# A graph, mixing and expert layer on one core: fp32r queries, a ring of 36 steps, and a late stage regrouped

## The chip, the cores and the metric

The kernel runs on one NeuronCore of a Trainium2 chip. The metric is the device time of one execution in microseconds (us). Three timed runs of the kernel before gave 1132.15, 1137.81 and 1140.00 us; their median, 1137.81 us, is what the change is held against.

## What is computed

One layer takes x (3125 nodes, 256 features) and 53,125 edges sorted by their destination. It has three parts. The reference, cut to what matters:

```python
xn = layernorm(x)
# gnn: 8 heads of 32; softmax over the edges of each destination node
q, k, v = split((xn @ W_qkv + b_qkv).reshape(N, 8, 96))
scores = einsum(k[src], q[dst]) * 32 ** -0.5
probs = segment_softmax(scores, dst)
message = segment_sum(v[src] * probs, dst)
gnn = concat([xn, message]) @ W_out + b_out
# mix: linear attention without a softmax, q @ (k.T @ v / N) @ Wfc.T
x = x + gnn + mix(xn)
# ffn: top-1 routing over 8 experts of capacity ceil(1.25 N / 8) = 489
h = layernorm(x); probs = softmax(h @ gate_w + gate_b); idx = argmax(probs)
y = relu(h[expert rows] @ w1 + b1) @ w2 + b2, scaled by the chosen probability
x = x + y
```

## The kernel before

The program has three blocks with a barrier of all engines between them.

**project_stage** (L199 on). For each of 25 tiles of 128 nodes TensorE computes q, k and v. The keys and values go to a table in HBM (`kv_tab`). The queries stay in SBUF as three bf16 parts whose sum is the fp32 value (`q3`): ScalarE writes the first (L477), VectorE the remainder `q_rest` (L648), and GpSimd splits that into two more (L376, L378).

**edge_stage** (L773 on). The edges are cut into 440 steps of up to 128 edges that never cross a tile of 128 destination nodes. Four steps make a batch (`BS = 4`, 110 batches), four batches a chunk (16 steps, 28 chunks), over which the softmax runs. Every engine walks the same list, `over(eng, body)`, with `first` the number of the batch; the place of a batch within its chunk is called phase 0 to 3 here (`first % BC`). In body `first`:

- GpSimd gathers the 128 rows of k and v of each step with an indirect DMA (L878) into a ring of 40 steps (`RING`, ten batches). It waits until the batch that held the slot has been weighted.
- VectorE builds the one-hot matrix of the destination of each edge, `hotT` in bf16 (L1021), from `rel_wide`, which SyncE loads chunk by chunk; multiplies keys and expanded queries (L1103) and sums by head (L1111); in phases 0 and 1 it does the softmax of the chunk before; and it weights the values of the batch six behind (`LAG`, L1040).
- TensorE in body `first` first adds up four steps of batch `first - 7` (`add_up`: L1213 adds one step into a PSUM bank, L1217 clears the flags of a bank for the next tile), between them transposes a one-hot matrix (L1208), in phases 0 and 1 does small products of the softmax, and last expands the queries of batch `first + 1` (`expand`, L1162): per step three matmuls, `hotT` of 128 x 128 against each part of `q3`, 256 columns. In phase 3 it loads the next 16 table words just ahead of the expansion.
- ScalarE copies a finished tile's bank out of PSUM at each step (`flush`, L964; each flush waits for the one before it and for `summed`, and TensorE's L1217 of step m waits for flush m - 1), and then prepares the next batch: L954 copies the transposed one-hot matrix, L958 the probabilities. In phase 1 it also makes the rise of the running maximum (L938, L940) ahead of the flushes.

**late_stage** (L1356 on). A loop of 25 tiles: GpSimd divides a tile of message by the softmax sum (`message`, L1551), TensorE transposes it (L1936), ScalarE and VectorE split it into two fp32r parts (L1634, L1737), TensorE computes the output in two groups of matmuls (L1966 and L1972 from xn, L1984 from the message), VectorE adds it to x and takes statistics (L1753, L1758). Between these TensorE runs products whose result nobody reads (`stay_busy`, L1954). Tiles are routed to experts in six groups (`ENDS = [5, 10, 15, 19, 22, NB]`): for a group that ends at tile b, VectorE runs `to_logits`, `to_choice` and `to_rows` in iterations b+2, b+3 and b+5, GpSimd makes 1/std (`roots`, L1559 and L1561) in b+3, ScalarE normalises one tile per iteration with two passes (L1646, L1649), TensorE counts tokens (`count`, L1947 and L1948) at the end of iteration b+4, and GpSimd scatters rows to the experts' buffers (L1568), one tile per iteration from b+8. After all 25 tiles have been scattered, eight experts follow, 48 matmuls of 490 columns and 96 of 256 columns in fp32r each (L2013).

## Time and profile before

| | us |
|---|---|
| median of 3 runs | 1137.81 |
| lowest and highest | 1132.15, 1140.00 |
| the profiled execution, its own time | 1138.17 |
| its span, first to last instruction | 1136.4 |
| PE busy in the span | 966.4 |
| DVE busy | 789.5 |
| POOL busy | 623.3 |
| ACT busy | 480.2 |

The profiled execution took 1138.17 us, 1.8 us more than its span and 0.4 us more than the median. PE is TensorE, DVE VectorE, ACT ScalarE, POOL GpSimd. The span falls into the projection (to 155 us), the edge stage (155 to 816), the tile loop of the late stage (817 to 904), the routing of the last tiles (to 926) and the experts. Busy shares are averages over these; which engine holds a stage up is seen only in the stage.

### The profile page before, as it was taken

The numbers are of one execution on the slowest core, as the hardware profiler recorded it, in microseconds if no ns is written. First come the engines' busy times: TensorE is split into PE (matmuls) and PEld (weight loads), VectorE is DVE, ScalarE is ACT, GpSimd is POOL, SyncE is SP. The second block draws the span as 40 slices with busy tenths as digits, with TensorE's granted clock in tenths as the row PEclk, the third lists the DMA queues.
The fourth block names the chain that finished last, engine by engine and source line by source line (L and its number), as shares of the span: only waits on it lengthen the run. The fifth ranks groups of instructions, "written<-read, shape, count | busy, mean of one in ns | idle before, by whom it ended". The sixth has DMA issues, their size and how long they took to land. (4 is left out here: it accounts for less than half of the span.)

```text
span 1136.4 us, 22680 instructions
## 1 busy us (share of the span) xinstructions
PE 966.4 (85%) x5840; PEld 714.4 (63%) x5840; DVE 789.5 (69%) x1582; ACT 480.2 (42%) x1195; POOL 623.3 (55%) x653
## 2 busy tenths in 40 slices
PE   3888938888989888988989889888899739999995
PEld 2665715566656665665666656656577518888885
DVE  4436325888878887888787878885256737887784
ACT  1322301444444444444343434444413347776672
POOL 4522346777777777777777777750124542222332
PEclk9999968999999999999998999998699959999998
DMA  6443587777777777777777777750167322554430
GB/s 208 151 105 128 173 254 205 217 217 209 222 215 215 217 227 213 214 213 225 214 213 218 222 214 212 218 155 1 51 190 238 120 95 82 134 151 131 121 81 2
DMA packets 94392, 195.69 MB, mean 172 GB/s; under 512 B 18501, under 2 KB 49919, under 8 KB 94276
## 3 DMA queue, kind: packets, MB, share of 16 engines
q0 software_dynamic: 41200, 120.02, 37.8%
q1 hardware_dynamic: 50522, 71.83, 19.7%
q10 hardware_dynamic: 2554, 2.38, 0.6%
q8 instruction: 62, 1.02, 0.4%
q14 instruction: 54, 0.44, 0.1%
HBM read 169.28 MB, written 28.66 MB: 174 GB/s over the span
## 5 line engine op out<-in xcount | busy, mean ns | idle before, releaser
L878 POOL DMA_INDIRECT kv<-kv_tab,src_step x440 | 465.7, 1058 | 150.0 <-issue 133.1
L964 ACT ACTIVATE xacc<-ps_acc x441 | 172.4, 391 | 326.1 <-PE ps_acc L1217 234.1
L1213 PE MATMUL ps_acc<-weighted,hot 128*128 128x264 f32 x880 | 300.3, 449 | 9.5 <-DVE ps_acc L1033 2.4
L1162 PE MATMUL ps_q<-q,hotT 128*128 x1320 | 193.8, 290 | 68.4 <-issue 30.1
L1162 PEld LDWEIGHTS ps_q<-q,hotT 128*128 128x128 bf16 x1320 | 127.3, 100 | 117.0 <-issue 77.9
L1213 PEld LDWEIGHTS ps_acc<-weighted,hot 128*128 128x128 f32 x880 | 141.3, 202 | 58.8 <-issue 38.5
L1103 DVE TENSOR_TENSOR prod<-kv,ps_q 128x1024 f32<-128x1024 f32 x110 | 133.8, 1216 | 30.4 <-issue 14.9
L1040 DVE TENSOR_TENSOR weighted<-kv,probs 128x1024 f32<-128x1024 f32 x110 | 133.9, 1217 | 16.4 <-PE ps_acc L1217 8.5
L1624 POOL DMA_INDIRECT out_dram<-yb,token x32 | 53.1, 1658 | 153.1 <-DVE yb L1900 152.8
L1111 DVE TENSOR_REDUCE scores<-prod 128x32 f32<-128x1024 f32 x110 | 133.2, 1211 | 2.9
L1217 PE MATMUL ps_acc<-ident 128*128 128x2 bf16 x440 | 74.9, 170 | 1.7 <-ACT xacc L964 0.9
L2013 PE MATMUL ps_y<-w_hi,hid_hi 128*128 128x256 f32 x256 | 72.7, 284 | 0.3 <-DVE w_lo L1876 0.3
L1217 PEld LDWEIGHTS ps_acc<-ident 128*128 128x128 bf16 x440 | 44.3, 101 | 44.4 <-issue 28.1
L2013 PE MATMUL ps_y<-w_hi,hid_lo 128*128 128x256 f32 x256 | 72.1, 281 | 0.0
L2013 PE MATMUL ps_y<-w_lo,hid_hi 128*128 128x256 f32 x256 | 72.0, 281 | 0.0
L713 PE MATMUL ps_qkv<-w_part,xnT_now 128*128 128x384 f32 x300 | 69.4, 368 | 0.0
L954 ACT ACTIVATE hot<-ps_hot 128x512 f32<-128x512 bf16 x110 | 65.3, 594 | 1.8 <-PE ps_acc L1217 1.0
L1908 DVE TENSOR_TENSOR hid_lo<-hid,hid_hi 128x512 fp32r<-128x512 f32 x64 | 44.1, 689 | 23.0 <-ACT hid_hi L1712 23.0
L1056 DVE TENSOR_TENSOR_SCAN fwd<-pen,ps_acc 128x128 f32<-128x128 bf16 x28 | 11.8, 421 | 65.8 <-PE ps_acc L1172 65.8
L713 PEld LDWEIGHTS ps_qkv<-w_part,xnT_now 128*128 128x128 f32 x300 | 53.3, 199 | 4.6 <-issue 4.6
L2013 PE MATMUL ps_h<-xbT_hi,w_hi 128*128 128x490 f32 x128 | 52.9, 413 | 2.1 <-DVE xbT_lo L1864 2.1
L1710 ACT ACTIVATE hid<-ps_h,b1T 128x489 f32<-128x489 f32 x64 | 43.0, 672 | 19.0 <-PE ps_h L2013 15.4
(318 smaller groups left out, 1606.2 us busy)
## 6 DMA issues: line engine op xcount, KB each, us to landing
w_raw<-in_L_ffn_w_dram SPq DMA_DIRECT2D x16, 1024.0 KB, 5.4
rel_wide<-rel_rows SPq DMA_DIRECT2D x28, 512.0 KB, 5.8
kv<-kv_tab,src_step POOLq DMA_INDIRECT x440, 3.9
xnT_rows<-xnT_now SPq DMA_DIRECT2D x25, 256.0 KB, 2.3
kv_tab<-kv SPq DMA_DIRECT2D x25, 256.0 KB, 2.1
hid_hi<-xnT_rows SPq DMA_DIRECT2D x25, 256.0 KB, 3.5
x_buf<-kv SPq DMA_DIRECT2D x8, 520.0 KB, 7.5
xb<-x_buf SPq DMA_DIRECT2D x8, 520.0 KB, 5.2
```

The lines of the kernel that those rows point to most:

```text
L713: pe.matmul(ps_qkv[:, n % 2, a, 0:W3], xnT_now[:, n % 3, x_part * KD + k, :], w_parts[w_part][:, k, a * W3:(a + 1) * W3], start=(x_part + ...
L878: pool.indirect_dma_start(kv[:, BS * g % RING + m, :], None, kv_tab, bass.IndirectOffsetOnAxis(ap=t["src_step"][:, column:column + 1], axi ...
L954: act.activation(hot[:, g % 2, :], turned_hot, ACT.Copy).then_inc(hot_ready, 1)
L964: act.activation(t["acc"][:, tile, :], ps_acc[:, bank, 0:W], ACT.Copy).then_inc(flushed, 1)
L1040: dve.tensor_tensor(weighted[:, g % 2, :, :].rearrange("p s (h c) -> p s h c", c=DH + 1)[:, :, :, 0:DH], values(ring(g)), probs[:, g // BC ...
L1103: dve.tensor_tensor(by_head(prod[:, :, :]), keys(ring(g)), by_head(ps_q[:, :, :]), ALU.mult)\
L1111: dve.tensor_reduce(scores[:, g // BC % 2, g % BC * BS * H:(g % BC + 1) * BS * H] .rearrange("p (s h) -> p s h", h=H), by_head(prod[:, :, ...
L1162: last = pe.matmul(ps_q[:, m, :], hotT[:, g % HOTS, m * P:(m + 1) * P], t["q3"][:, bass.ds((steps[m] >> 4) + part * D, D)], start=(part == ...
L1213: pe.matmul(ps_acc[:, bass.ds(bank, 1), 0:W], hot[:, (at.first - SUM) % 2, m * P:(m + 1) * P], weighted[:, (at.first - SUM) % 2, m, :], st ...
L1217: pe.matmul(ps_acc[:, bass.ds(fresh, 1), W:W + 2], t["ident16"][:, :], t["ident16"][:, 0:2], start=True, stop=True, skip_group_check=True) ...
L1624: pool.indirect_dma_start(out, bass.IndirectOffsetOnAxis(ap=token[:, e % 2, q:q + 1], axis=0), yb[:, e % 2, q, :], None, bounds_check=N - ...
L2013: last = pe.matmul(out_ps, a, b, start=(n == 0), stop=(n == len(passes) - 1))
```

## The change

Projection and edge stage:

- The queries are kept as two fp32r parts (`q2`) instead of three bf16 parts. VectorE writes the second part itself; the two operations of GpSimd per tile are gone.
- `expand` multiplies each step's one-hot matrix with two parts, 8 matmuls of 256 columns per batch instead of 12. The one-hot matrix must be fp32r too, so ScalarE copies `hotT` (bf16, 128 x 512) into a new single buffer `hotR` (`copy_one_hot`). That copy of batch `first + 1` stands near the head of ScalarE's body `first`, ahead of the rise and the flushes, and waits for `q_ready` of batch `first` (the matmuls that read the one buffer).
- The ring has 36 steps instead of 40, nine batches. `rel_wide` is loaded batch by batch (110 loads of 128 KB for 28 of 512 KB). Some small tiles share room.

Late stage:

- Five groups instead of six (`ENDS = [6, 11, 16, 21, NB]`).
- ScalarE normalises in one pass, scale and bias together. `minus_mean` is mean times 1/std now and is made after `rooted`.
- `exponentials` moves from b+2 to b+3, `roots` from b+3 to b+4, `count` from the end of iteration b+4 to the middle of b+5. GpSimd may scatter two tiles per iteration.
- One filling product per tile instead of three.
- At the end, `to_rows` of the fourth group stands directly ahead of the phases of the last.

```diff
-RING = 40
+RING = 36
...
-                    for m in range(BS):
-                        for part in range(3):
-                            last = pe.matmul(ps_q[:, m, :], hotT[:, g % HOTS, m * P:(m + 1) * P],
-                                             t["q3"][:, bass.ds((steps[m] >> 4) + part * D, D)],
-                                             start=(part == 0), stop=(part == 2))
+                    for m in range(BS):
+                        for part in range(2):
+                            last = pe.matmul(ps_q[:, m, :], hotR[:, 0, m * P:(m + 1) * P],
+                                             t["q2"][:, bass.ds((steps[m] >> 4) + part * D, D)],
+                                             start=(part == 0), stop=(part == 1))
...
+                def copy_one_hot(g):
+                    act.wait_ge(hotT_ready, g + 1)
+                    if g >= 1:
+                        act.wait_ge(q_ready, g)
+                    act.activation(hotR[:, 0, :], hotT[:, g % HOTS, :], ACT.Copy).then_inc(hotR_ready, 1)
...
                     if first in mixes and first < SUM:
                         mixes[first]()
+                    if first + 1 < BATCHES:
+                        copy_one_hot(first + 1)
...
-    ENDS = [5, 10, 15, 19, 22, NB]
+    ENDS = [6, 11, 16, 21, NB]
...
-                    act.activation(h[:, n, 0:D], x1[:, n, :], ACT.Identity, bias=minus_mean[:, n:n + 1]).then_inc(h_ready, 1)
                     act.wait_ge(rooted, 3 + 2 * g)
-                    act.wait_ge(h_ready, 2 * n + 1)
-                    act.activation(h[:, n, 0:D], h[:, n, 0:D], ACT.Copy, scale=rstd[:, n:n + 1]).then_inc(h_ready, 1)
+                    act.activation(h[:, n, 0:D], x1[:, n, :], ACT.Identity, bias=minus_mean[:, n:n + 1],
+                                   scale=rstd[:, n:n + 1]).then_inc(h_ready, 1)
...
-                    stay_busy(1)
+                    g = group_that_ended(n, 5)
+                    if g is not None:
+                        if g == 0:
+                            pe.wait_ge(b1_ready, 1)
+                        count(g)
                     if n + 1 < NB:
                         turn(n + 1)
-                    stay_busy(2)
+                    stay_busy(1)
```

ScalarE's queue at the head of a body of phase 1, before (`hot` and `weighted` close the body ahead; `rise` is L938, the L964 rows are the first flush):

```order
L954 ACTIVATE hot<-ps_hot 128x512 [waits summed,hot_turned]
L958 ACTIVATE weighted<-probs 128x32 [waits probs_ready]
L938 ACTIVATE rise<-run_f,run_b 8x1 [waits climbed,run_done]
L940 ACTIVATE rises<-ident,rise 8x8 [waits rise_ready]
L964 REGISTER_ALU [waits flushed,summed]
L964 ISA
L964 REGISTER_ALU
L964 ACTIVATE xacc<-ps_acc 128x264
```

and now:

```order
L944 ACTIVATE hot<-ps_hot 128x512 [waits summed,hot_turned]
L954 ACTIVATE weighted<-xacc 128x32 [waits probs_ready]
L950 ACTIVATE hotR<-hotT 128x512 [waits q_ready,hotT_ready]
L928 ACTIVATE rise<-run_f,run_b 8x1 [waits climbed,run_done]
L930 ACTIVATE rises<-ident,rise 8x8 [waits rise_ready]
L960 REGISTER_ALU [waits flushed,summed]
L960 ISA
L960 REGISTER_ALU
L960 ACTIVATE xacc<-ps_acc 128x264
```

The copy into `hotR`, with a wait for TensorE, now stands ahead of the rise and of the first flush.

TensorE's queue in the late stage around the count of the first group, before (L1966 opens a tile, L1936 transposes the next tile's message, L1954 are the filling products, L1984 closes the tile):

```order
L1984 MATMUL ps_y<-hid_lo 128x264 x5
L1947 MATMUL ps_s<-chosen,upper 128x40 [waits ready,counted,b1_ready]
L1948 MATMUL ps_s<-chosen,ones 128x40
L1966 MATMUL ps_y<-hid_lo,hid_hi 128x272 [waits evac2,tile_in2]
L1966 MATMUL ps_y<-hid_lo,hid_hi 128x272 x5
L1972 MATMUL ps_y<-hid_lo 128x264 x2
L1954 MATMUL ps_h<-ident 128x512
L1936 MATMUL ps_T<-ident,xb 128x128 [waits msgT_low,msg_ready]
L1936 MATMUL ps_T<-ident,xb 128x128
L1954 MATMUL ps_h<-ident 128x512 x2
L1984 MATMUL ps_y<-hid_lo 128x264 [waits msgT_low]
```

and now:

```order
L1976 MATMUL ps_y<-hid_lo,hid_hi 128x272 [waits evac2,tile_in4]
L1976 MATMUL ps_y<-hid_lo,hid_hi 128x272 x5
L1982 MATMUL ps_y<-hid_lo 128x264 x2
L1957 MATMUL ps_s<-chosen,upper 128x48 [waits ready,counted,b1_ready]
L1958 MATMUL ps_s<-chosen,ones 128x48
L1946 MATMUL ps_T<-ident,xb 128x128 [waits msgT_low,msg_ready]
L1946 MATMUL ps_T<-ident,xb 128x128
L1964 MATMUL ps_h<-ident 128x512
L1998 MATMUL ps_y<-hid_lo 128x264 [waits msgT_low]
```

The count has moved from between two tiles to the middle of a tile, and two of three filling products are gone.

GpSimd's queue where the first scatters stand, before (L1551 is `message`, L1559 and L1561 are `roots`, L1568 a scatter):

```order
L1551 TENSOR_TENSOR xb<-xacc,rden 128x256 [waits turned2] x5
L1559 TENSOR_SCALAR var_eps<-mv 128x5 [waits aggregated]
L1561 TENSOR_TENSOR rstd<-var_eps,minus_half 128x5 [waits rooted2]
L1568 DMA x_buf<-h,to_row 4096x260 [waits ready,routed,h_ready]
L1551 TENSOR_TENSOR xb<-xacc,rden 128x256 [waits turned2]
```

and now:

```order
L1552 TENSOR_TENSOR xb<-xacc,rden 128x256 [waits turned2] x4
L1569 DMA x_buf<-h,to_row 4096x260 [waits ready,routed,h_ready] x2
L1552 TENSOR_TENSOR xb<-xacc,rden 128x256 [waits turned2]
L1560 TENSOR_SCALAR var_eps<-mv 128x5 [waits aggregated]
L1562 TENSOR_TENSOR rstd<-var_eps,minus_half 128x5 [waits rooted2]
L1569 DMA x_buf<-h,to_row 4096x260 [waits ready,routed,h_ready] x2
L1552 TENSOR_TENSOR xb<-xacc,rden 128x256 [waits turned2]
```

Four scatters and the roots of a group now stand between three messages, where one scatter stood between two.

## Rows read from the trace of the kernel before

**Rows 1.** Groups of instructions in 300 to 600 us (line, engine, operation; busy, mean ns; idle before).
```profile
L878 POOL DMA_INDIRECT kv<-kv_tab,src_step x220 | 233.7, 1062 | 67.0 <-issue 67.0
...
L1162 PE MATMUL ps_q<-q,hotT 128*128 x648 | 94.2, 287 | 23.0 <-issue 16.8 <-DVE hotT L1021 3.7 <-DVE prod L1103 1.7
...
L954 ACT ACTIVATE hot<-ps_hot 128x512 f32<-128x512 bf16 x53 | 31.5, 594 | 0.0
```
**Rows 2.** Chunks of the edge stage, first and last of 25 (length; busy by engine; clock; DMA).
```profile
208.77:230.40 21.63, 19.10 (x126) 13.21 (x126) 18.24 (x28) 9.72 (x29) 17.06 (x16) 1.00 0.70 206
...
746.65:769.10 22.45, 20.01 (x127) 14.18 (x128) 18.33 (x28) 9.81 (x29) 9.87 (x9) 0.94 0.42 124
```
**Rows 3.** Timeline of POOL, a long gather (start, duration).
```profile
422.37 1.99 POOL L878 DMA_INDIRECT kv<-kv_tab,src_step  x1 [0.30 <-issue]
```
**Rows 4.** Timeline of DVE at the same time.
```profile
422.33 1.22 DVE L1040 TENSOR_TENSOR weighted<-kv,probs 128x1024 f32<-128x1024 f32 x1
```
**Rows 5.** Timeline of PE: two expansions, and an add_up of phase 1.
```profile
406.47 1.76 PE L1162 MATMUL ps_q<-q,hotT 128*128 x12 [1.72 <-issue]
...
412.34 1.48 PE L1162 MATMUL ps_q<-q,hotT 128*128 x12
413.66 0.61 PE L1213 MATMUL ps_acc<-weighted,hot 128*128 128x264 f32 x2
...
416.13 0.17 PE L1217 MATMUL ps_acc<-ident 128*128 128x2 bf16 x1
```
**Rows 6.** Timeline of ACT in the same body: rise and first flush.
```profile
412.14 0.28 ACT L938 ACTIVATE rise<-run_f,run_b 8x1 f32<-8x1 f32 x1
...
412.78 0.39 ACT L964 ACTIVATE xacc<-ps_acc  x1
```
**Rows 7.** Timeline near the end of the edge stage: an add_up with a late flush.
```profile
778.09 0.71 PE L1213 MATMUL ps_acc<-weighted,hot 128*128 128x264 f32 x2
...
778.96 0.39 ACT L964 ACTIVATE xacc<-ps_acc  x1
...
781.23 0.17 PE L1217 MATMUL ps_acc<-ident 128*128 128x2 bf16 x1
```
**Rows 8.** Timeline of PE in an expert: fp32r matmuls of 256 columns.
```profile
1019.17 0.29 PE L2013 MATMUL ps_y<-w_hi,hid_hi 128*128 128x256 f32 x1
1019.29 0.28 PE L2013 MATMUL ps_y<-w_lo,hid_hi 128*128 128x256 f32 x1
```
**Rows 9.** Timeline in the second body of the edge stage: expansion beside a copy.
```profile
171.07 1.48 PE L1162 MATMUL ps_q<-q,hotT 128*128 x12
171.17 0.60 ACT L910 ACTIVATE weighted<-ps_acc 128x512 f32<-128x512 f32 x1 [3.79 <-PE ps_acc L1235]
```
**Rows 10.** The chain that ended last, in two tiles of the late loop.
```profile
837.45 0.43 PE ps_h L1954 x2
...
840.35 0.43 PE ps_h L1954 x2
```
**Rows 11.** Waits of PE in 819 to 905 us (total, times, longest).
```profile
PE ps_s L1947 <- DVE chosen L1800: 4.1, 3, 1.8
```
**Rows 12.** Timeline of POOL in the late loop: one over the root, a message.
```profile
877.47 1.20 POOL L1561 TENSOR_TENSOR rstd<-var_eps,minus_half 128x5 f32<-128x5 f32 x1
...
895.81 0.62 POOL L1551 TENSOR_TENSOR xb<-xacc,rden 128x256 f32<-128x256 f32 x1
```
**Rows 13.** Timeline of DVE: last tile taken out; last group's choice and rows.
```profile
904.21 0.42 DVE L1753 TENSOR_TENSOR xacc<-x_last,ps_y 128x256 f32<-128x256 f32 x1 [1.87 <-PE ps_y L1984]
...
916.73 0.18 DVE L1792 TENSOR_REDUCE total<-ex 128x3 f32<-128x24 f32 x1 [0.29 <-ACT ex L1640]
...
919.69 0.16 DVE L1825 SCALAR_TENSOR_TENSOR to_row<-missed,row_f 128x3 int32<-128x3 f32 x1
```
**Rows 14.** Timeline of POOL: the last two scatters.
```profile
923.05 0.97 POOL L1568 DMA_INDIRECT x_buf<-h,to_row  x1 [0.30 <-issue]
924.33 0.97 POOL L1568 DMA_INDIRECT x_buf<-h,to_row  x1 [0.30 <-issue]
```

More of the change, by code:

```diff
@@ L1007, in body @@
                         mixes[first]()
+                copy_one_hot(0)
                 over(act, body)
@@ L1598, in _ @@
                     allowed = max((b for a, b in GROUPS if b + 8 <= n), default=0)
-                    if sent < allowed:
-                        scatter(sent)
-                        sent += 1
+                    for _ in range(2):
+                        if sent < allowed:
+                            scatter(sent)
+                            sent += 1
                 pool.memset(hid[:, :, CAP:CAP_ROWS], 0.0).then_inc(pad_zero, 1)
-                for g, (a, b) in enumerate(GROUPS):
-                    if NB - 3 <= b < NB:
-                        roots(g)
+                late = [g for g, (a, b) in enumerate(GROUPS) if b + 4 >= NB]
+                for g in late[:-1]:
+                    roots(g)
                 while sent < GROUPS[-2][0]:
@@ L1610, in _ @@
                 pool.memset(hid_hi[:, :, CAP:CAP_ROWS].bitcast(F32), 0.0).then_inc(pad_zero, 1)
-                roots(len(GROUPS) - 1)
+                roots(late[-1])
                 while sent < NB:
@@ L1855, in _ @@
                     aggregate(n)
-                for g, (a, b) in enumerate(GROUPS):
+                last = len(GROUPS) - 1
+                for g, (a, b) in enumerate(GROUPS[:-1]):
                     for phase, later in ((to_logits, 2), (to_choice, 3), (to_rows, 5)):
-                        if b + later >= NB:
+                        if b + later >= NB and (phase is not to_rows or g < last - 1):
                             phase(g)
+                to_rows(last - 1)
+                to_logits(last)
+                to_choice(last)
+                to_rows(last)
                 def split_rows(e):
```

105 lines of the change are left out of this document (47 added, 58 removed).

## The prediction, made before the changed kernel ran

> **What bounds the kernel now.** I read the time by stage first, then for each stage the groups, the chain of waits and the timeline. The projection (to 155 us) ends in a wait for DMAs, and its PE is full; GpSimd's two split operations per tile wait for VectorE there, so taking them away frees nothing that anybody waits for: 0.
>
> The edge stage is 25 even chunks of 16 steps and a ramp at either end. The first of them takes 21.63 us, the last 22.45, and from 208.77 to 769.10 they average 560.33 / 25 = 22.41 us [rows 2]. Two paces lie close together there. The first is GpSimd's: 220 gathers are busy 233.7 us and idle 67.0 between, so one takes 1.367 us, 16 take 21.9 [rows 1]. A gather takes 0.95 us when alone; one that began 0.04 us after VectorE began its weighting took 1.99 [rows 3, 4]; with 0.30 between gathers, a mean of 1.367 for 1.25 is about one such meeting a batch. The second is the loop of TensorE, ScalarE and VectorE, with PE busy 19 to 20 us of a chunk [rows 2]. GpSimd hardly ever waits for the ring, and in the later chunks it is up to three batches ahead. So the loop sets the pace, by 0.5 us a chunk, and **no saving on TensorE can bring the stage more than 25 x (22.41 - 21.9) = 13 us**; the changed kernel keeps the 440 gathers and the weighting that delays them.
>
> The late loop is TensorE end to end: two filling groups of neighbouring tiles stand 2.90 us apart on the chain that ended last [rows 10]. Only 4.1 us of its PE waits go to VectorE's choice [rows 11]. The last tile is out at 904.21 [rows 13], and then GpSimd scatters until 925.30 [rows 14] while everybody waits. The experts behind that are untouched.
>
> **The expansion.** Twelve matmuls take 1.48 us, 1.76 in the slower case [rows 5], one alone 0.287 [rows 1]: a pace of (1.48 - 0.28) / 11 = 0.11 to 0.135. In fp32r with 256 columns the pace is 0.12 [rows 8]. So eight instead of twelve save 4 x 0.12 = 0.5 us a batch, 2.0 a chunk, 55 us over 110 batches if nothing else moved. Matmuls of fp32r with weights read through a register do not occur before; the bounds are 0.11 and 0.22 (their weights not hidden, see below).
>
> The Trainium skill has a rule against this: TensorE: Matmul & The Clock Gate, section Weight-path perf modes, has the fast weight load off for FP32 inputs, so that a load costs more than in bf16. If loads could not hide behind matmuls and a pair took twice the bf16 pace of 0.11, eight would last 1.8 us, the whole saving would be gone and the stage some 50 us slower than by the sum. The experts' matmuls each load new fp32r weights too and still start 0.12 us apart [rows 8], so the trace denies that this binds, and the sum goes by the row.
>
> **The copy on ScalarE.** A 128 x 512 copy costs 0.594 us [rows 1]; from SBUF I take 0.6. ScalarE has room, but it is in order, and the copy waits for the end of the expansion, just where `add_up` begins, with the flushes behind it. TensorE's clears each wait for a flush. What a late flush costs is in the trace: in [rows 7] the first flush came 0.87 us after the add_up began, and the last clear stood at 781.23 - 778.96 = 2.27 after that flush. In [rows 5, 6] the first flush was early (412.78 against 413.66), and the last clear came 2.47 after the start. So a first flush later than 0.2 us after the start is paid in full. By phase:
> - phase 0: other products stand before the add_up, the copy fits: 0.
> - phase 1: the copy starts some 0.4 us after the add_up's start (the expansion's tail and a semaphore), takes 0.52 until the next starts, and the rise, which now stands behind it, 0.64 (412.14 to 412.78 [rows 6]). First flush at 1.56, last clear at 1.56 + 2.27 = 3.83 for 2.47: 1.35 us.
> - phase 2: 0.65 + 2.27 = 2.9: 0.45 us.
> - phase 3: the table load of ScalarE stands ahead as well, about 0.77 + 2.27 = 3.0, for some 2.8 now: 0.2 us.
>
> That is 2.0 us a chunk: **what the four matmuls give, the flush chain takes back, and the 25 chunks change by 0**. The ends: 13 us gained if the copy hides (GpSimd's pace then binds), 13 lost at 0.5 more per chunk. In the first four batches the expansion ran beside ScalarE's copy of the mix product [rows 9]; now it waits for that and for `hotR`, 1.2 us less the 0.5 saved, each: +0 to +3, I take +1, since the gathers are awaited there too. Ring of 36: GpSimd may still be three batches (16 us) ahead, and four gathers need 5.5 and land 4 later by the same pace: 0. The smaller `rel_wide` loads have four batches to land: 0.
>
> **The clock.** A chunk with the granted clock at 1.00 takes 21.63 us, one at 0.94 takes 22.45 [rows 2]: part of the latter ran at 1.2 GHz, behind the stop for the table load (1.72 us idle [rows 5]). By the same view, whose first and last rows stand there, 9 of the 25 are free of it. With fewer matmuls and longer waits for flushes more may fall: all nine would cost 9 x 0.8 = 7 us. I take +2.
>
> **The late loop.** Three fillers last 0.64 us of a tile's 2.90 (two stand at 0.43 [rows 10]); two fewer give 0.43, the period becomes 2.47, 25 x 0.43 = 10.8 us. The count now stands half a tile later, and the 4.1 us of waits [rows 11] go: 14.9 in sum. What is late next: VectorE's phases fit into iterations of 2.47 with at most 0.5 to spare or lacking per group: 1 us. GpSimd must fit four scatters (1.2 each with gaps), roots (1.5 with its first part) and the message (0.62) [rows 12] between messages that TensorE awaits 2 x 2.47 apart: 1.2 x 4 + 1.5 + 0.62 x 2 = 7.5 against 4.9, less the lead of one message: about 1.5 us late for each of two groups, 3 us. VectorE's normal work and the one-pass normalising, off the path, add nothing. The loop gains 14.9 - 4 = 11 (bounds 6 and 15).
>
> **The routing of the last tiles.** Now GpSimd ends 925.30 - 904.21 = 21.1 us after the last tile is taken out. Afterwards: VectorE still has the choice of the fourth group and its rows, which take about 919.85 - 916.73 = 3.1 for both [rows 13], two statistics and 1 us of lag: rows known at 5.3. Then nine scatters at 1.28 (924.33 - 923.05 [rows 14]) back to back, 11.5 us, the last group's rows being known by 10.6, before its turn. End at 17: **4 us gained** (2 to 5).
>
> **Sum.** Projection 0, ramp +1, chunks 0, clock +2, loop -11, last tiles -4: -12, which against the profiled execution's 1138.2 gives 1126.2; that execution stands 0.4 above the median of the runs. I say 1126.
>
> **The rivals.**
> - *The flush chain and the clock* (the other side). If the last clear costs 0.5 us more per chunk than I count, because VectorE's weighting waits for the later probabilities too, and each chunk then spends 0.8 more at 1.2 GHz in the longer holes: 25 x 1.3 = 32 us lost, less 15 in the late stage: 1138 + 32 - 15 + 1 = 1156. It decides from 0.6 us a chunk up. For it: the path through phase 1 runs over ScalarE twice, and every second chunk is on the edge already. Against: PE stays busy some 18 of 22.4 us. The Trainium skill (the same page, section Why this matters for your kernels) asks for no idle gaps between bursts of matmuls, as the clock falls after them; that would speak for this rival, and the lower clock behind the table load agrees. 14 in 100.
> - *The copy hides.* If ScalarE's copy is shorter or the flushes catch up, the loop outruns GpSimd, whose 21.9 us bind: 13 us less, 1112. For it: ScalarE is busy under 10 of 22 us. Against: order, not load, makes the wait. 18 in 100.
> - *The late loop finds a new bound.* With fillers gone its phases and GpSimd's double scatters eat 8 of the 11 us: 1134. 22 in 100.
>
> **Chances.** My forecast 46 in 100, with a range of its own of 1119 to 1131. A measurement of this kernel can tell about 1%, 11.4 us, from no change: 1126.4 and 1149.2 are the marks. The forecast's case lies half below 1126.4 (0.25 of 0.46), the hidden copy wholly (0.18), of the late bound 0.05: faster 0.48. Slower by over 1% is most of the first rival, 0.10. The rest 0.42. The range takes in the hidden copy and the late bound and part of the first rival: 1110 to 1146.
>
> **What would show it.** In the trace after: expansions of x8 in 1.0 to 1.2 us; the copy into `hotR` at about 0.6 us; in phase 1 the first flush 1.3 to 1.7 us after the add_up begins and the last clear 3.6 to 4.0; chunks of 22.0 to 22.8 us; 16 gathers in 21.9. In the late loop 2.4 to 2.5 us between neighbours' fillers, waits of TensorE for messages near the paired scatters, and from the last tile to the last scatter's end 17 us. Chunks at 21.9 would show the copy hidden; chunks above 23.2 with a clock under 0.90 the first rival; a loop above 78 us the third.

## The result, and the profile after

The changed kernel took 1150.31 us (median of 20 runs, 1140.14 to 1158.97), the kernel before 1133.09 us beside it (20 runs): a ratio of 1.0139 with a 95% interval of 1.0111 to 1.0166 (the quotient of the two medians is 1.0152, inside it). It is 1.4% slower. I had forecast 1126 with a range of 1110 to 1146. One of the 20 runs of the changed kernel, and the profiled execution of e2 below, fell into a slower state at a lower clock and are left out of the ratios. The profiled execution has a span of 1155.0 us, 18.6 more than before; it took 1156.8 us, 6.5 above the median.

By stage: the first gather begins at 158.00 (before 154.81), the first softmax sweep at 199.43 (187.79), the last sweep at 822.88 (789.36); the last tile of the late loop is out at 925.46 (904.21), and the last scatter ends at 942.18 (925.30 [rows 14]). So the edge stage ends 33.5 us later: 3.2 are a later first gather, 8.4 the ramp from there to the first sweep, 21.4 the 25 chunks. 15 of the 33.5 come back behind it.

Stretches of the changed kernel: the 25 chunks together, the first bodies of the edge stage, a chunk of the quick kind, one of the slow kind (length; busy by engine; granted clock; DMA).

```profile
219.70:801.45 581.75, 491.57 (x2751) 353.87 (x2750) 460.57 (x701) 307.68 (x826) 409.66 (x401) 0.92 0.71 204
165.00:185.00 20.00, 17.16 (x48) 9.63 (x47) 8.30 (x9) 2.43 (x6) 15.13 (x17) 0.59 0.81 227
336.63:358.93 22.30, 18.54 (x111) 13.49 (x112) 18.31 (x29) 12.49 (x34) 16.34 (x17) 0.98 0.74 214
449.99:476.56 26.57, 22.54 (x111) 16.89 (x112) 18.52 (x29) 12.52 (x34) 17.24 (x19) 0.76 0.68 196
```

The same two stretches of the kernel before, all 25 chunks and the first bodies:

```profile
208.77:769.10 560.33, 497.51 (x3151) 344.42 (x3152) 459.40 (x700) 245.45 (x725) 426.67 (x401) 0.96 0.73 212
165.00:185.00 20.00, 17.39 (x93) 11.32 (x91) 9.46 (x13) 2.78 (x8) 15.23 (x16) 0.98 0.79 235
```

A chunk takes 581.75 / 25 = 23.27 us on average, where it took 22.41. TensorE has 400 matmuls less to do and is busy 6 us less, yet the stretch is 21.4 us longer. The clock is 0.92 for 0.96. In the first bodies it is 0.59 for 0.98: in 20 us there TensorE got through 48 matmuls for 93. (The change needs four fewer per body, and its first gather came 3.2 us later, so the two stretches are not quite the same work.)

Timeline of the changed kernel (start, duration; in brackets the idle time before and what ended it): the start of a phase 0, just after the stop for the table load, then phase 1 of the same chunk.

```profile
498.73 1.11 PE L1214 MATMUL ps_acc<-weighted,hot 128*128 128x264 f32 x2
...
503.72 1.20 PE L1163 MATMUL ps_q<-q,hotR 128*128 x8
...
504.76 0.60 PE L1214 MATMUL ps_acc<-weighted,hot 128*128 128x264 f32 x2
505.01 0.63 ACT L950 ACTIVATE hotR<-hotT 128x512 fp32r<-128x512 bf16 x1 [1.37 <-PE ps_q L1163]
505.55 0.28 ACT L928 ACTIVATE rise<-run_f,run_b 8x1 f32<-8x1 f32 x1
506.19 0.39 ACT L960 ACTIVATE xacc<-ps_acc  x1
506.93 0.17 PE L1218 MATMUL ps_acc<-ident 128*128 128x2 bf16 x1 [1.01 <-ACT xacc L960]
506.94 0.39 ACT L960 ACTIVATE xacc<-ps_acc  x1 [0.35 <-ACT xacc L960]
...
508.44 0.17 PE L1218 MATMUL ps_acc<-ident 128*128 128x2 bf16 x1
```

The copy starts 0.25 us after the add_up, the rise waits behind it, the first flush comes 1.43 us after the add_up's start and the last clear 3.68 after it. In [rows 5, 6] the last clear stood 2.47 after it. TensorE's second clear waits 1.01 us for the flush, and between one flush and the next ScalarE is idle for 0.35 us. At 498.73 two products take 1.11 us where two took 0.71 [rows 7]: this is the 1.2 GHz level, behind the stop for the table load.

Timeline of the changed kernel in the first bodies: copy of the mix product, copy into `hotR`, expansion.

```profile
176.69 0.60 ACT L900 ACTIVATE weighted<-ps_acc 128x512 f32<-128x512 f32 x1 [7.56 <-PE ps_acc L1236]
177.18 0.62 ACT L950 ACTIVATE hotR<-hotT 128x512 fp32r<-128x512 bf16 x1
...
177.96 2.07 PE L1163 MATMUL ps_q<-q,hotR 128*128 x8 [1.31 <-ACT hotR L950]
```

In [rows 9] the expansion ran beside the copy of the mix product. Now TensorE stands for 1.31 us while ScalarE makes two copies, and the eight matmuls take 2.07 us, the slow level again.

Waits of the changed kernel in 250 to 760 us (total, times, longest):

```profile
ACT hotR L950 <- PE ps_q L1163: 111.3, 87, 3.1
...
POOL kv L870 <- DVE weighted L1039: 49.1, 28, 3.8
...
DVE weighted L1039 <- ACT xacc L972: 25.5, 22, 2.1
...
PE ps_acc L1218 <- ACT xacc L960: 22.2, 25, 1.0
```

GpSimd now waits for the ring because the loop is late. TensorE's 25 waits for a flush and VectorE's 22 for the probabilities (1.3 us in two waits before) are about one of each a chunk: what stands behind the copy in phase 1.

The late stage of the changed kernel: two neighbours' filling products, the last tile taken out, the last scatter.

```profile
870.59 0.38 PE L1964 MATMUL ps_h<-ident 128*128 128x512 bf16 x1
...
873.11 0.38 PE L1964 MATMUL ps_h<-ident 128*128 128x512 bf16 x1
...
925.46 0.41 DVE L1757 TENSOR_TENSOR xacc<-x_last,ps_y 128x256 f32<-128x256 f32 x1
...
941.20 0.98 POOL L1569 DMA_INDIRECT x_buf<-h,to_row  x1 [0.30 <-issue]
```

Tiles are 2.52 us apart, and the last scatter ends 942.18 - 925.46 = 16.7 us after the last tile.

### The profile page after: what moved, and what is told of

The parts are those of the page before. It is cut to its first block and busy times, and to the rows that moved or that the text cites. A ratio compares the mean times of both kernels' runs of the same rounds, so it can differ in the third digit from the quotient of the medians.

```text
span 1155.0 us, 21508 instructions
## 1 busy us (share of the span) xinstructions
PE 958.5 (83%) x5348; PEld 728.6 (63%) x5348; DVE 781.3 (68%) x1554; ACT 537.7 (47%) x1279; POOL 573.0 (50%) x601
## 3 DMA queue, kind: packets, MB, share of 16 engines
q0 software_dynamic: 41200, 120.02, 37.1%
## 5 line engine op out<-in xcount | busy, mean ns | idle before, releaser
L870 POOL DMA_INDIRECT kv<-kv_tab,src_step x440 | 447.8, 1018 | 282.7 <-issue 218.7
L1214 PE MATMUL ps_acc<-weighted,hot 128*128 128x264 f32 x880 | 312.9, 470 | 5.4 <-DVE ps_acc L1032 2.3
L1163 PE MATMUL ps_q<-q,hotR 128*128 x880 | 151.8, 319 | 71.2 <-issue 44.3
L1214 PEld LDWEIGHTS ps_acc<-weighted,hot 128*128 128x128 f32 x880 | 148.2, 211 | 53.5 <-issue 25.4
L1163 PEld LDWEIGHTS ps_q<-q,hotR 128*128 128x128 f32 x880 | 128.2, 203 | 80.5 <-issue 78.6
L1039 DVE TENSOR_TENSOR weighted<-kv,xacc 128x1024 f32<-128x1024 f32 x110 | 134.2, 1220 | 44.9 <-ACT xacc L972 35.6
L950 ACT ACTIVATE hotR<-hotT 128x512 fp32r<-128x512 bf16 x110 | 69.2, 629 | 153.6 <-PE ps_q L1163 137.2
L1626 POOL DMA_INDIRECT out_dram<-yb,token x32 | 52.9, 1653 | 155.0 <-DVE yb L1910 153.3
L1218 PE MATMUL ps_acc<-ident 128*128 128x2 bf16 x440 | 77.0, 175 | 33.2 <-ACT xacc L960 26.2
L703 PE MATMUL ps_qkv<-w_part,xnT_now 128*128 128x384 f32 x300 | 72.1, 380 | 0.0
L703 PEld LDWEIGHTS ps_qkv<-w_part,xnT_now 128*128 128x128 f32 x300 | 55.9, 208 | 4.8 <-issue 4.8
```

The source lines that it names most:

```text
L703: pe.matmul(ps_qkv[:, n % 2, a, 0:W3], xnT_now[:, n % 3, x_part * KD + k, :], w_parts[w_part][:, k, a * W3:(a + 1) * W3], start=(x_part + ...
L870: pool.indirect_dma_start(kv[:, BS * g % RING + m, :], None, kv_tab, bass.IndirectOffsetOnAxis(ap=t["src_step"][:, column:column + 1], axi ...
L950: act.activation(hotR[:, 0, :], hotT[:, g % HOTS, :], ACT.Copy).then_inc(hotR_ready, 1)
L1039: dve.tensor_tensor(weighted[:, g % 2, :, :].rearrange("p s (h c) -> p s h c", c=DH + 1)[:, :, :, 0:DH], values(ring(g)), probs[:, g // BC ...
L1163: last = pe.matmul(ps_q[:, m, :], hotR[:, 0, m * P:(m + 1) * P], t["q2"][:, bass.ds((steps[m] >> 4) + part * D, D)], start=(part == 0), st ...
L1214: pe.matmul(ps_acc[:, bass.ds(bank, 1), 0:W], hot[:, (at.first - SUM) % 2, m * P:(m + 1) * P], weighted[:, (at.first - SUM) % 2, m, :], st ...
```

## The experiments

Fourteen kernels, each timed in five rounds (e9 in three) beside the kernel before on the same chip (1132.3 to 1135.3 us). "Chunk" is the mean of the 25 chunks, "ramp" the time from the first gather to the first sweep, both from the run's own profile. A profile is one execution and can lie off the median: 1156.8 us for the change, 1138.2 for the kernel before, 1133.0 for e3, 1179.6 for e2. The edge stage of the kernel before, unaltered in e1, e11 and e14, has chunks of 22.17 to 22.41 and ramps of 32.6 to 35.0 in four profiles, so that much is scatter.

| run | us | ratio to before, 95% | chunk | ramp |
|---|---|---|---|---|
| before | 1133.1 | | 22.41 | 33.0 |
| the change | 1150.3 | 1.0139 (1.0111 to 1.0166) | 23.27 | 41.4 |
| e1 late stage only | 1117.4 | 0.9867 (0.9836 to 0.9897) | 22.17 | 32.6 |
| e2 edge stage only | 1166.3 | 1.0267 (1.0236 to 1.0298) | 23.39 | 42.4 |
| e3 copy ahead of the mix | 1139.3 | 1.0033 (1.0003 to 1.0063) | 22.94 | 31.3 |
| e4 two bf16 parts | 1128.6 | 0.9955 (0.9929 to 0.998) | 22.18 | 32.3 |
| e5 copy after first flush | 1113.1 | 0.9802 (0.9756 to 0.9848) | 22.03 | 33.2 |
| e6 halves between flushes | 1114.2 | 0.9839 (0.9798 to 0.988) | 21.98 | 31.3 |
| e7 copy of 8 columns | 1128.2 | 0.995 (0.9922 to 0.9977) | 22.33 | 37.2 |
| e8 ring of 36, small loads | 1132.0 | 0.9987 (0.996 to 1.0014) | 22.07 | 35.0 |
| e9 one operand | 1087.2 | 0.9592 (0.9554 to 0.9631) | 20.79 | 32.1 |
| e10 fillers ahead of the table | 1129.8 | 0.996 (0.9932 to 0.9988) | 22.31 | 41.0 |
| e11 one filler, rest as before | 1142.3 | 1.0071 (1.0036 to 1.0106) | 22.38 | 33.6 |
| e12 probabilities in PSUM | 1061.8 | 0.9339 (0.9305 to 0.9373) | 19.99 | 37.1 |
| e13 after flush, and fillers | 1112.0 | 0.9774 (0.9729 to 0.9819) | 21.96 | 37.2 |
| e14 late stage, three fillers | 1126.8 | 0.9903 (0.9868 to 0.9938) | 22.26 | 35.0 |

### The two halves: e1 and e2

The edit of e1 puts `late_stage` of the change into the kernel before, that of e2 the reverse.

> Projection and edge stage of the kernel before, late stage of the changed kernel. The two profiles put the loss in the edge stage (last sweep 33.5 us later) and a gain behind it (the span is only 18.6 us longer). Theory A (the two halves add up, late stage gains 15 us): 1133 - 15 = 1118 us, ratio 0.987. Theory B (part of the late gain is only slack that the later edge stage gave, such as weights loaded by then): the gain is under 8 us, 1125 us or more.

> Projection and edge stage of the changed kernel, late stage of the kernel before. Theory A (the halves add up): 1150 + 15 = 1165 us, ratio 1.028 to before. Theory B (the halves interact): under 1155.

The late stage gives 1.3% (15 us), the edge stage costs 2.7% (30 us), and the sum of the two is the change. Theory A of both. The whole error of my forecast lies in the edge stage.

### The ramp: e3

```diff
-                    if first in mixes and first < SUM:
-                        mixes[first]()
-                    if first + 1 < BATCHES:
+                    if first < SUM:
                         copy_one_hot(first + 1)
+                        if first in mixes:
+                            mixes[first]()
+                    elif first + 1 < BATCHES:
+                        copy_one_hot(first + 1)
```

> The changed kernel, with the copy into hotR ahead of the copies of the mix products in the first bodies (before body 7), so that an expansion runs beside the copy of the product as it did before. Theory A (the ramp of 41.4 us from first gather to first sweep against 33.0 comes from TensorE standing still while ScalarE does both copies, and from the clock that falls with it): the ramp returns to 33 us or 2 less, the clock there is near 1.00, time 1150 - 8 = 1142. Theory B (the ramp's low clock is chance, the copies cost 1.2 us less 0.5 a body as predicted): 2 to 3 us gained, ramp of 38 to 40 at a low clock. The 25 chunks stay at a mean of 23.3 in both.

The ramp fell from 41.4 to 31.3 us and the time by 11 us. The direction is theory A's; the size is less sure, as e3's profile also has shorter chunks (22.94 for 23.27) that its edit doesn't touch. The four stops of TensorE for ScalarE's copies (1.16 to 1.52 us each in the change) are gone. Over all profiles, the four kernels with the copy behind the mix (the change, e2, e10, and e7, whose copies are shortened only from body 8 on) have ramps of 37.2 to 42.4, 40.5 on average; the six with the copy ahead of it (e3, e5, e6, e9, e12, e13) have 31.3 to 37.2, 33.7 on average. So what I had priced at 1 us costs about 7.

That the clock falls because of these stops is not shown. The same stretch of e3 and of e13, which have the same order there:

```profile
165.00:185.00 20.00, 18.08 (x78) 12.62 (x78) 10.42 (x14) 5.55 (x12) 15.13 (x17) 0.88 0.80 235
```

```profile
165.00:185.00 20.00, 20.00 (x58) 13.25 (x58) 8.60 (x11) 4.16 (x8) 13.52 (x15) 0.55 0.76 228
```

In e13 TensorE has no stop in these 20 us, yet its clock is 0.55 and its ramp 37.2 us; e12 is the same (37.1). What sets the clock in the ramp stays open.

The first gather lies anywhere between 152.7 and 158.1 us in these profiles, so I don't put the 3 us by which it came later in the change down to the change.

### What four matmuls are worth: e4

```diff
-                        for part in range(3):
+                        for part in range(2):
```

> The kernel before with the third bf16 part of the queries left out of the expansion (two matmuls per step in place of three; the third part of the product is left out of the computation). No copy, no fp32r. It measures what the four matmuls are worth. My prediction said at most 0.5 us a chunk, 13 us, since GpSimd's 16 gathers take 21.9 us: chunks of 21.9, 1133 - 13 = 1120. Rival: the gathers have room (mean 1.02 us where the loop was slower, as in the changed kernel, 16 x 1.32 = 21.1), chunks of 20.5 to 21.1 and 1133 - 33 to - 50, about 1090; or the loop is bound by ScalarE's flush chain even before, and the time moves by under 5 us.

The third part is left out of the computation here. The time fell by 5 us (0.45%); the profile's chunks have a mean of 22.18, which is no less than the 22.17 of e1, whose edge stage is the kernel before's. Two neighbouring chunks of e4 and, in the second, VectorE's wait for gathered keys:

```profile
276.13:296.05 19.92, 17.36 (x111) 11.88 (x112) 18.03 (x29) 9.77 (x29) 15.65 (x15) 1.00 0.73 211
296.05:320.65 24.60, 18.91 (x111) 12.89 (x111) 18.19 (x30) 9.82 (x29) 19.42 (x18) 0.86 0.70 204
```

```profile
310.51 1.22 DVE L1103 TENSOR_TENSOR prod<-kv,ps_q 128x1024 f32<-128x1024 f32 x1 [4.16 <-issue]
312.01 1.88 PE L1162 MATMUL ps_q<-q,hotT 128*128 x8 [4.06 <-DVE prod L1103]
```

The loop takes 19.9 us as long as gathered batches lie ready, then they run out, everything stands for 4 us, and the clock falls in that stretch. The mean is that of the gathers: 325 of them in 250 to 700 us average 1.086 us with 0.30 between, 16 make 22.2. That is why not even 13 us came of it. It is the floor that I had put at 21.9, and the way in which it shows: not as an even pace, but as quick chunks and long ones.

### The copy's place and length: e5, e6, e7

```diff
                             flush(at.batch(BS, m + 2 - BS * SUM), bass.ds(tile & 3, 1), bass.ds(tile >> 2, 1))
+                            if m == 0 and first + 1 < BATCHES:
+                                copy_one_hot(first + 1)
```

e5 also has e3's order in the first bodies, and so have e6, e9, e12 and e13. e6 copies columns 0 to 255 behind flush 0 and 256 to 511 behind flush 1; e7 leaves the copy at its place and shortens it from body 8 on; the other 504 columns are left out of the computation:

```diff
+                    cols = slice(0, BS * P if g <= SUM else 8)
-                    act.activation(hotR[:, 0, :], hotT[:, g % HOTS, :], ACT.Copy).then_inc(hotR_ready, 1)
+                    act.activation(hotR[:, 0, cols], hotT[:, g % HOTS, cols], ACT.Copy).then_inc(hotR_ready, 1)
```

> The changed kernel, with the copy of the first bodies ahead of the mix copies as in e3, and in every later body behind the first flush in place of ahead of the rise and all flushes. Theory A (the order on ScalarE costs the time: an unsplit copy between two flushes lengthens the chain by 0.52 - 0.35 = 0.2 us only, since 0.35 of it lies in the gap between two flushes): last clear of phase 1 at 2.6 to 2.8 after the add_up's start (3.70 in the changed kernel), chunks of 22.0 to 22.4, then GpSimd's gathers bind; time 1139 - 15 = 1124 or less. Theory B (the fp32r products, the ring of 36 or the lower clock cost the time, not the order): chunks stay at 22.9, 1139.

> As e5, but the copy in two halves of 256 columns, one behind the first flush and one behind the second. Theory A: each half takes 0.25 to 0.35 us and fits the gap of 0.35 between flushes; phase 1's last clear at 2.5, no body loses, the loop runs at 20 to 21 us a chunk until it has used up GpSimd's lead, and the mean is that of the gathers, 22.0 to 22.2; time 1116 to 1120. Theory B: 1139 as e3. A third possibility is that two instructions cost more than one, and it comes out behind e5.

> The changed kernel, its copy at its place with its waits, but of 8 columns only from body 8 on (the rest of the one-hot matrix is left out of the computation). It parts the wait for the expansion's end from the copy's own length. Theory A: the copy shortens from 0.63 to about 0.22 us, the first flush of phase 1 comes 0.35 to 0.4 sooner but still waits for the expansion, last clear at 3.3; a chunk gains 0.7 to 1.0 us, time 1150 - 18 to - 25. If only the wait counts: under 5 us gained. If only the length counts: the whole 1.2 us a chunk and 1120.

Timeline of e5 in phase 1:

```profile
477.11 0.39 ACT L960 ACTIVATE xacc<-ps_acc  x1
477.72 0.61 PE L1216 MATMUL ps_acc<-weighted,hot 128*128 128x264 f32 x2
477.98 0.63 ACT L950 ACTIVATE hotR<-hotT 128x512 fp32r<-128x512 bf16 x1 [0.48 <-PE ps_q L1165]
...
478.64 0.39 ACT L960 ACTIVATE xacc<-ps_acc  x1
...
480.14 0.17 PE L1220 MATMUL ps_acc<-ident 128*128 128x2 bf16 x1
```

The first flush is done before the add_up begins, the copy lies in front of the second, and the last clear comes 2.42 us after the start, as in the kernel before. One copy of 0.63 us, moved behind one flush, takes the kernel from e3's 1139.3 to 1113.1 us. Splitting it gives nothing more, and both are at GpSimd's 22.0. e7 shows that the length counts as well as the wait: with 8 columns the last clear of phase 1 stands 3.26 after the start (median of 25 bodies; 3.68 in the change, 2.42 in e5), so about a third of the delay is the copy's length and two thirds its wait for the expansion, with the rise behind it. My forecast for e7, 18 to 25 us, held (22), in part by luck: its profile has a ramp 4 us shorter than the change's with the same code there, and its gathers never wait for the ring and average 1.084 us, so that GpSimd may already hold it back.

### Ring and loads: e8

```diff
-RING = 40
+RING = 36
```

and the loads of `rel_wide` as in the change.

> The kernel before with a ring of 36 steps and the loads of rel_wide batch by batch, nothing else. My prediction costed both at 0: 1135, chunks of 22.4. Rival: VectorE's gathers wait for the ring and the stage has less lead over a slow stretch; with the 49 us of waits of GpSimd for a free slot in the changed kernel that could be 0.3 to 0.5 us a chunk, 1143 to 1148.

0.9987: no difference that can be told, and in 250 to 700 us GpSimd never waits for the smaller ring here. GpSimd's 49 us of waits in the changed kernel are a consequence of the late loop, not a cause.

### The clock: e10

```diff
+                    if ph == BC - 1 and BC < first < BATCHES:
+                        pe.wait_ge(factor_ready, at.chunk())
+                        for _ in range(8):
+                            pe.matmul(small[:, 128:512], t["ident16"][:, :],
+                                      t["pen"][:, 0:3, 0:P], start=True, stop=True)
                     if ph == BC - 1 and first + 1 < TIMES:
                         load_steps(first + 1)
```

> The changed kernel with eight products that nobody reads (384 columns, 0.16 us each) on TensorE in every fourth batch, ahead of the table load during which it otherwise stands for 1.9 us. Nothing else waits for them, and they end before the load does. Theory A (half of the chunks pay 0.9 to 1.3 us in phase 0 because the clock falls behind that stop): phase 0 lasts 5.1 us in all chunks (median now 6.0), granted clock 0.97 or more, chunks of 22.3 to 22.5, time 1150 - 20 = 1130. Theory B (the clock follows the whole chunk's load, not the one stop): phase 0 stays at 5.1 to 6.4, the time within 5 us of 1150. A loss would show that the products delay the expansion.

Stretches of e10, all 25 chunks and one of them:

```profile
216.76:774.60 557.84, 497.80 (x2951) 348.17 (x2951) 458.63 (x700) 307.60 (x826) 409.08 (x401) 0.99 0.75 214
371.83:393.90 22.07, 19.81 (x119) 13.78 (x119) 18.30 (x29) 12.27 (x34) 16.18 (x17) 1.00 0.77 214
```

Timeline of TensorE in e10 at the stop: the fillers, then the expansion.

```profile
368.49 1.47 PE L1340 MATMUL ps_mixed<-pen,ident 128*128 128x384 bf16 x8
...
370.33 1.35 PE L1163 MATMUL ps_q<-q,hotR 128*128 x8 [0.38 <-issue]
```

They take 1.47 us, and only 0.38 of the stop is left idle; in the change it is 1.68 (medians). Eight products that nobody reads, 200 in the 25 chunks, made the changed kernel 20 us faster. 23 of the 25 chunks have a granted clock of 1.00, two have 0.86. Phase 0 takes 5.11 to 5.26 us in each; in the change it took 5.1 in six chunks, 5.4 to 6.4 in seventeen and 8.9 in two. Theory A. The kernel also gives the price of the flush chain less what the four matmuls save: its usual chunk of 22.07 us against the 21.63 of the kernel before at a clock of 1.00 [rows 2]: 0.44 us. GpSimd doesn't set that pace: in 250 to 700 us its gathers average 1.018 us, which makes 21.1 a chunk, and it waits 20.7 us for the ring. No run puts the fillers into the kernel before, so what its own lower clock costs it is read from its chunks alone.

The Trainium skill (TensorE: Matmul & The Clock Gate, section Why this matters for your kernels) asks for no idle gaps between bursts of matmuls; the trace agrees, with e10's clock of 0.99 for 0.92 once the stop of 1.7 us in each chunk is covered.

### What is left in the chunks: e9, e13, e12

e13 is e5 with the fillers of e10. e9 is e5 with another weighting, and e12 is e13 with the probabilities in PSUM:

```diff
-                    dve.tensor_tensor(
+                    dve.tensor_scalar(
...
-                        values(ring(g)),
-                        probs[:, g // BC % 2, g % BC * BS:g % BC * BS + BS, :].unsqueeze(3).to_broadcast([P, BS, H, DH]),
-                        ALU.mult).then_inc(weighted_ready, 1)
+                        values(ring(g)), 0.5, None, ALU.mult).then_inc(weighted_ready, 1)
```

```diff
+        shares = ps_acc[:, BANKS, P:P + 2 * CH * H].rearrange("p (a c h) -> p a c h", a=2, h=H)
...
+                    act.activation(shares[:, chunk % 2, :, :].rearrange("p c h -> p (c h)"), turned_scores, ACT.Copy)\
+                        .then_inc(probs_ready, 1)
...
-                        probs[:, g // BC % 2, g % BC * BS:g % BC * BS + BS, :].unsqueeze(3).to_broadcast([P, BS, H, DH]),
+                        shares[:, g // BC % 2, g % BC * BS:g % BC * BS + BS, :].unsqueeze(3).to_broadcast([P, BS, H, DH]),
...
+                    if at.first >= LAG:
+                        pe.wait_ge(weighted_ready, min(at.batch(1, 1 - LAG), BATCHES))
```

> The kernel of e5, but VectorE's weighting multiplies the values by a constant in place of the probabilities (the probabilities are left out of the computation), so that it reads one operand from SBUF and not two. Theory A (the chunks of 22.0 in e5 and e6 are GpSimd's: 16 gathers at 1.08 + 0.30, and the 1.08 in place of 0.95 comes from one gather in four that meets the weighting): the long gathers of 1.4 to 2.0 us go, the mean falls to 0.95 to 0.98, the chunks to 20.0 to 21.0, time 1113 - 25 to - 45. Rival B (the gathers are long for another reason, such as the DMA queues or the scores): the mean stays at 1.08 and the time at 1113. Rival C: the clock falls further, since TensorE is no longer full, and takes the gain: mean of the gathers 0.97, but chunks of 21.5 or more.

> e5 (copy behind the first flush) and the eight filling products of e10 together. In e5 the chunks average 22.03 us, GpSimd's 16 gathers at 1.08 + 0.30. Theory A (GpSimd binds once the copy is out of the way): the clock of phase 0 comes back but the chunks stay at 21.9 to 22.1, time 1113 within 3 us, though e10 gained 20 us from the same fillers. Theory B (the effects add): chunks of 21.3 or less, 1113 - 15 or more.

> e13, and ScalarE copies the probabilities of a chunk a second time, into a free part of the PSUM bank of the turned scores, from where VectorE's weighting reads them; everything is computed. The weighting then reads one operand from SBUF. Theory A (the long gathers are those that meet an operation of VectorE with two operands in SBUF, as e9 says): gathers of 0.95 to 1.0 us on average, chunks of 20.3 to 21.0, time 1113 - 25 to - 40, about 1080. Theory B (in e9 the gain came from the shorter weighting or from a lost wait for the probabilities): mean of the gathers stays at 1.05 or more, 1110. The second copy adds 0.2 to 0.3 us ahead of the weighting of phase 2, in either case.

e13 came out at 1112.0 against e5's 1113.1: the fillers that gave the changed kernel 20 us give nothing once GpSimd binds. Its chunks lie between 19.7 and 24.7 us and average 21.96. Then e12 took 50 us off. Groups of instructions in 250 to 700 us, of e5, of e13, of e9 and of e12:

```profile
L870 POOL DMA_INDIRECT kv<-kv_tab,src_step x325 | 352.5, 1085 | 99.0 <-issue 99.0
```

```profile
L870 POOL DMA_INDIRECT kv<-kv_tab,src_step x328 | 350.4, 1068 | 99.9 <-issue 99.9
```

```profile
L870 POOL DMA_INDIRECT kv<-kv_tab,src_step x346 | 346.8, 1002 | 105.4 <-issue 105.4
...
L1041 DVE TENSOR_SCALAR weighted<-kv 128x1024 f32<-128x1024 f32 x87 | 61.5, 707 | 2.5 <-ACT xacc L972 1.9 <-PE ps_acc L1218 0.2
```

```profile
L872 POOL DMA_INDIRECT kv<-kv_tab,src_step x359 | 340.5, 948 | 109.4 <-issue 101.8 <-DVE weighted L1045 7.6
...
L1045 DVE TENSOR_TENSOR weighted<-kv,ps_acc 128x1024 f32<-128x1024 f32 x90 | 108.8, 1209 | 0.0
```

The 25 chunks of e12:

```profile
213.55:713.29 499.74, 471.47 (x2951) 342.35 (x2951) 452.73 (x700) 303.96 (x851) 378.16 (x400) 1.00 0.79 236
```

In e12 VectorE's weighting takes the same 1.21 us as ever, but one of its operands comes from PSUM, and a gather takes 0.948 us on average where it took 1.068 in e13 and 1.085 in e5. Sixteen at 0.948 + 0.30 make 19.97, and the chunks are 19.99, each between 19.7 and 20.8, with the clock at 1.00 in all 25. So the floor was gathers held up by the weighting. The traces show it gather by gather: in e5 all 54 gathers above 1.3 us overlap a weighting, and of the 200 that overlap none the longest takes 0.99; in e12 144 gathers overlap one and average 0.951. e9 had shown it only in part (1.002): its operation with one operand runs in 0.707 us, and 21 gathers that met it still took over 1.3 us. I had forecast about 1080 for e12, from gathers of 0.95 to 1.0 us and chunks of 20.3 to 21.0; the gathers came out at the short end, and it took 1061.8. The 0.12 us by which a gather is shorter than in e13 makes 1.9 us for sixteen, and the chunks fell by 1.97.

The floor is no constant. With the late loop of the change fewer gathers are long (20 of 314 above 1.3 us, mean 1.018); where the loop runs faster, more are (54 of 325 in e5).

The Trainium skill (SBUF — State Buffer, section Who interferes with whom) says that a VectorE instruction with two inputs in SBUF takes a port that GpSimd's reads need, and that VectorE's fast modes of one input can do so too. The trace agrees on both: 1.085 us with two inputs, 1.002 with one in a fast form, 0.948 with the second in PSUM.

### The late stage: e11 and e14

e11 drops two fillers per tile from the kernel before; e14 has the late stage of the change with three:

```diff
-                    stay_busy(1)
                     if n + 1 < NB:
                         turn(n + 1)
-                    stay_busy(2)
+                    stay_busy(1)
```

> The kernel before with one filling product per tile of the late loop in place of three, nothing else: groups, count and scatters as before. Theory A (each tile of 2.90 us is TensorE's, so two fillers less give 0.40 us): tiles 2.50 us apart, but the waits for VectorE's choice grow from 4.1 us to 8 to 10, since the count stays at its place: 1134 - 6 = 1128. Theory B (the fillers hold up the clock and without them it falls): as slow as before or slower, a clock under 0.95 in the loop.

> Projection and edge stage before, late stage of the change (five groups, count half a tile later, one-pass normalising, two scatters), but three filling products per tile as before. Theory A (the new places of count, roots and scatters are what makes a missing filler a gain): tiles of 2.90 us, no waits for VectorE's choice (4.1 us before), the last tiles' routing in 16.7 us for 21.1; time 1133 - 4 - 4 = 1125, and the step from here to one filler is worth 7 to 8 us where it cost 9 us alone. Theory B (the fillers are a loss in either, and e11 was a chance of the clock): 1128 or more.

The loop, from the first message to the last tile out, takes 84.2 us before, 88.0 in e11, 78.0 in e14, and 74.5 and 73.8 with both (e1, the change). Stretches of the loop, of e11, then of e14:

```profile
820.00:909.00 89.00, 79.63 (x434) 65.83 (x434) 52.68 (x230) 24.37 (x62) 37.06 (x58) 0.83 0.52 171
```

```profile
819.00:897.00 78.00, 75.22 (x482) 60.52 (x481) 48.12 (x216) 18.37 (x47) 37.14 (x57) 0.98 0.61 195
```

e11 is theory B's: its plain tiles are 2.5 us apart, but behind the waits for VectorE's choice stand tiles of 4 to 4.9 us, the granted clock of the loop is 0.83 (0.98 before), and the kernel is 8 us slower. The rest of the late change (e14: groups, places of count and roots, one-pass normalising, two scatters) takes 6.3 us off the loop and 4.4 off the last tiles without touching a filler. Only on top of that do two fillers less give something: 3.4 to 4.2 us of loop, not the 10.8 of my prediction or the 7 to 8 that I expected before e14. The loop then waits for messages (5.6 us in the change, 2.7 in e1), and its clock is 0.91 in e1. That step rests on the loops of single profiles; the intervals of e14 and e1 overlap.

## Why the prediction was wrong

Wrong in size and sign. I had put the edge stage at +3 us and it cost 30, from three terms: the flush chain less the saving (0 forecast, 11 measured), the clock in the chunks (2, about 10) and the ramp (1, about 7). My starting point was also 5 us high, 1138.2 for a median of 1133.1. Point by point:

- **Projection, 0.** Not contradicted. The first gather starts at 155.0 us on average over the six kernels with the old projection and at 155.8 over the ten with the new one, and single kernels differ by up to 5 us.
- **Ramp, +1 (0 to +3): failed.** It cost about 7 us (e3 and the means above). I had added up the waits of ScalarE's copies less the saving; TensorE stood four times for 1.16 to 1.52 us, and the stretch ran at a clock of 0.59, which I hadn't counted. How much of that clock is due to the stops is open (e13).
- **Four matmuls save 0.5 us a batch: nearly right.** From the start of an expansion to the next add_up it is 1.98, 1.32, 1.66 and 1.89 us in the four bodies of a chunk before, and 1.43, 1.04, 1.12 and 1.44 in e10 (medians over the chunks with a clock of 1.00). That is 1.8 us a chunk for the 2.0 I had. The saving differs by place: 0.28 between phases 0 and 1, 0.45 to 0.55 elsewhere. The eight fp32r matmuls last 1.20 to 1.36 us where eight bf16 ones last 1.05 to 1.26 (e4), 0.10 to 0.15 more. The rule that I weighed from the Trainium skill (TensorE: Matmul & The Clock Gate, section Weight-path perf modes) would have made the expansion 1.8 us long; these runs don't part the weight loads from the rest of an fp32r matmul.
- **Flush chain.** Mechanism and phase right, the balance of 0 failed. First flush of phase 1 at 1.43 us after the add_up (I had said 1.56), last clear at 3.68 (3.83), phase 2 at 2.97 (2.9), phase 3 at 2.91 (3.0). Against the kernel before that is 1.2 us later in phase 1, 0.45 in phase 2 and 0.3 in phase 3, where I had 0.2. Missed: phase 0, where I had the copy at nothing, and the last clear comes 0.3 later (3.03 in e10 for 2.70). In sum the chain costs 2.3 us a chunk for 2.0 and the matmuls give 1.8 for 2.0: a loss of 0.44 in the chunks, 11 us, where I had 0.
- **GpSimd's floor of 21.9 a chunk: right** for a fast loop, 22.0 to 22.2 in e4, e5, e6 and e13, and its cause as well (e12).
- **Ring and loads, 0: right** (e8).
- **Clock, +2 (up to 7): failed.** The chunks lost 0.86 us each. 0.44 is the chain; the remaining 0.42, 10.5 us, is more time at the low level: the kernel before loses 22.41 - 21.63 = 0.78 a chunk to it, the change 23.27 - 22.07 = 1.20. e10 took nearly all of that away, including the part that the kernel before loses as well. By the scatter of the profiles the 0.42 may be 0.1 to 0.7. Four chunks of 26 us (one before) are part of it; why e3, with the same chunks otherwise, has only one stays open.
- **Late loop, -11: right in its sum** (-9.7 to -10.4), wrong in its parts, so the sum is luck: I gave the fillers 10.8 and the waits 4.1, less 4 for new ones; e14 and e1 give 6.3 for the rest of the change and 3.4 to 4.2 for the fillers.
- **Last tiles, -4: right**, 16.7 us against 17 forecast and 21.1 before.

The first rival was the right one in kind: 32 us in the edge stage by the flush chain and the clock together, on the other side, at 1156. That its total is near the 30 measured is partly luck: it asked for 1.3 us a chunk, the chunks lost 0.86, and the ramp made up the rest. It had the marks that I gave it (chunks above 23.2; its clock was 0.92, not under 0.90). I had given it 14 in 100 because TensorE "stays busy some 18 of 22.4 us"; e10 shows that the clock in the chunks hangs on the one stop all the same. What it said of VectorE came true as well: the weighting waits 25.5 us for the probabilities, 1.3 before. The second rival (the copy hides) fails at the copy's place and is what e5 turned it into. The third (a new bound in the late loop) did not come: the loop is 73.8 us, under its mark of 78.

## What to carry to other kernels

Where an engine takes its work in order, the place of a new instruction matters more than its length: look for the gap that a dependent pair leaves (0.35 us between two flushes here) and put it there, not ahead of the chain. Before TensorE is given less to do, ask who sets the pace and what the clock will do in the hole; a filler is worth nothing when another engine binds (e13) and 20 us when TensorE's own loop does (e10). And when GpSimd gathers all the time, an operand of VectorE's that can lie in PSUM should lie there.

## What the runs showed of the hardware that I had not expected

- With a stop of TensorE of 1.7 us in each chunk the change's chunks are 1.2 us longer than at a clock of 1.00; eight unread products of 1.47 us in it bring the granted clock from 0.92 to 0.99 and the kernel from 1150.3 to 1129.8 us.
- What the weighting costs the gathers can be had nearly in full: a mean of 0.12 us on each of 440 gathers is 53 us, and e12 gained 50 over e13.
- Fewer fillers alone made the kernel 8 us slower (e11).
- e12 computes everything and runs in 1061.8 us, 0.9339 (0.9305 to 0.9373) of the kernel before.
